# Latent attention of a Perceiver layer: value blocks as matmul weights, softmax sums by matmuls with ones, reciprocal by logarithm and exponential

### Which function is being tuned?

```python
def global_latent_attn(x, wq, w_kv_down, w_k_up, w_v_up, wo):   # H = 16 heads, KVH = 4 groups, HD = 16
    q = split_heads(x @ wq, H)
    latent = x @ w_kv_down
    k = split_heads(latent @ w_k_up, KVH)
    v = split_heads(latent @ w_v_up, KVH)
    q, k = (rope(q, BASE_G), rope(k, BASE_G))
    q, k = (qk_norm(q), qk_norm(k))
    k, v = (repeat_kv(k), repeat_kv(v))
    return merge_heads(sdpa(q, k, v, causal)) @ wo
...
x = x + cross_attention(layernorm(x), ctx)      # 64 queries, 1601 keys, 256 features
h = layernorm(x)                                # what follows is L0_attn
h = h + global_latent_attn(rmsnorm(h, norm1_w), ...)
h = h + local_gqa_attn(rmsnorm(h, norm2_w), ...)   # same shapes; 64 tokens lie in its window
x = x + h
x = x + top1_mixture_of_8_experts(layernorm(x))
```

### Which lines change?

Operands swapped, sums and reciprocal in the transposed layout.

Before, the exponentials are the weights (128 columns) and the values with their ones move (34 columns). The output has queries on the partitions; VectorE takes the reciprocal of the sums and multiplies, TensorE transposes, and ScalarE copies the result to SBUF. After, the values are the weights (32 columns, `v_bd`), written to one of four groups of 32 output partitions, and the exponentials move (128 columns). A second matmul per group has a block of ones as weights (`one_bd`), so that its output holds each head's sum on all 16 feature rows. ScalarE computes exp(-ln(sum)) from that output, and VectorE multiplies the two into the SBUF tile that the output projection reads. The transpose and the copy are gone. Fillers go from 3 + 1 to 2.

```diff
@@ -197,12 +197,13 @@
         ms_h, ln_h, r_h = (sb(n, [P, NH]) for n in ("ms_h", "ln_h", "r_h"))
         qn = sb("qn", [P, HC, 2 * DH])
         kn = sb("kn", [P, 2, GL, 2 * DH])
-        v_one = sb("v_one", [P, GL, 2, VW])
+
+        v_bd, one_bd = sb("v_bd", [P, GL, 2, DH]), sb("one_bd", [P, 2, DH])
 
         kq_t = sb("kq_t", [P, 3 * P])
         q_t = kq_t[:, P:3 * P].rearrange("p (i q) -> p i q", i=2)
         e_s = sb("e_s", [P, REP, 2 * NQ])
-        ol_rec, ol_n, ol_t = sb("ol_rec", [P, HC]), sb("ol_n", [P, HC, DH]), sb("ol_t", [P, P])
+        ol_log, ol_rec, ol_t = (sb(n, [P, P]) for n in ("ol_log", "ol_rec", "ol_t"))
         lg, ex, hit = (sb(n, [P, E]) for n in ("lg", "ex", "hit"))
         neg_l, lsum, lrec, first = (sb(n, [P, 1]) for n in ("neg_l", "lsum", "lrec", "first"))
         wgt, wgt_s = sb("wgt", [P, E]), sb("wgt_s", [P, E])
...
@@ -259,8 +260,7 @@
 
 
         turn_ps, qk_ps, v_ps, sl_ps = bank[0], bank[1], bank[2][:, 0:P], banks[:, 4:8, 0:2 * NQ]
-        ol_ps = bank[3][:, 0:REP * 2 * VW].rearrange("p (h f) -> p h f", h=REP)
-        att_ps, ot_ps, kt_ps = bank[1], bank[2][:, P:2 * P], bank[2][:, 2 * P:4 * P]
+        att_ps, sums_ps, ol_ps, kt_ps = bank[1], bank[2][:, P:2 * P], bank[3][:, 0:P], bank[2][:, 2 * P:4 * P]
         logits_ps, experts_ps, wgt_ps, fold_ps = bank[2], bank[4:8], bank[3], bank[1]
 
         def raw_part(n):
@@ -340,11 +340,12 @@
             pool.tensor_copy(mask_b[:], const[:, C_MASK:C_FOLD]).then_inc(small_ready, 1)
             pool.memset(qn[:], 0.0).then_inc(ones_set, 1)
             pool.memset(kn[:], 0.0).then_inc(ones_set, 1)
-            pool.memset(v_one[:], 0.0).then_inc(ones_set, 1)
-            pool.wait_ge(ones_set, 3)
+            pool.memset(v_bd[:], 0.0).then_inc(ones_set, 1)
+            pool.memset(one_bd[:], 0.0).then_inc(ones_set, 1)
+            pool.wait_ge(ones_set, 4)
             for f in range(2):
-                pool.memset(v_one[f * NQ:(f + 1) * NQ, :, f, DH:VW], 1.0).then_inc(ones_set, 1)
-                pool.wait_ge(ones_set, 4 + f)
+                pool.memset(one_bd[f * NQ:(f + 1) * NQ, f], 1.0).then_inc(ones_set, 1)
+                pool.wait_ge(ones_set, 5 + f)
             pool.memset(ones[:].bitcast(F32), 1.0).then_inc(ones_ready, 1)
             pool.memset(bv_wo[:], 0.0).then_inc(ones_ready, 1)
 
@@ -645,21 +646,31 @@
                             ins = pe.matmul(sl_ps[tok, i, :], kq_t[at, tok], q_t[at, :, tok],
                                             start=False, stop=True, skip_group_check=True)
                     ins.then_inc(sl_full, 1)
-                keep_clock(1)
+                keep_clock(1, bank[1])
+
 
                 pe.wait_ge(vone_ready, n)
                 if L == 0:
-                    pe.wait_ge(ones_set, 3)
-                for r in range(2):
-                    pe.wait_ge(el_ready, 2 * L + r + 1)
+                    pe.wait_ge(ones_set, 6)
+                turned = [(ol_ps, lambda g: v_bd[:, g], ol_full), (sums_ps, lambda g: one_bd[:], sums_full)]
+
+                def weigh_latent(r, into):
+                    out, weights, full = into
                     for g in range(GL):
-                        ins = pe.matmul(ol_ps[:, 2 * g + r], e_s[:, GL * r + g, :], v_one[:, g].rearrange("p f d -> p (f d)"),
-                                        start=True, stop=True)
-                ins.then_inc(ol_full, 1)
-                keep_clock(3, bank[1])
-                pe.wait_ge(oln_ready, n)
-                pe.transpose(ot_ps[:, 0:P], ol_n[:].rearrange("p h d -> p (h d)"), ident).then_inc(ol_turned, 1)
-                keep_clock(1, bank[1])
+                        at = slice(32 * (2 * g + r), 32 * (2 * g + r + 1))
+                        ins = pe.matmul(out[at], weights(g).rearrange("p f d -> p (f d)"), e_s[:, GL * r + g, :],
+                                        start=True, stop=True, skip_group_check=True)
+                    if r == 1:
+                        ins.then_inc(full, 1)
+
+                outputs, sums = turned
+                pe.wait_ge(el_ready, 2 * L + 1)
+                weigh_latent(0, sums)
+                weigh_latent(0, outputs)
+                pe.wait_ge(el_ready, 2 * L + 2)
+                weigh_latent(1, sums)
+                weigh_latent(1, outputs)
+                keep_clock(2, bank[1])
                 pe.wait_ge(olt_ready, n)
                 pe.wait_ge(wo_centred, 6 + 2 * L)
                 for e in range(2):
@@ -811,12 +822,12 @@
                 act.wait_ge(scale_ready, n)
                 act.wait_ge(v_lat_full, n)
                 if L == 0:
-                    act.wait_ge(ones_set, 5)
+                    act.wait_ge(ones_set, 6)
                 else:
                     act.wait_ge(ol_full, L)
                 for f in range(2):
                     tok = slice(f * NQ, (f + 1) * NQ)
-                    ins = act.activation(v_one[tok, :, f, 0:DH], v_ps[tok, 0:GL * DH].rearrange("p (g d) -> p g d", g=GL),
+                    ins = act.activation(v_bd[tok, :, f], v_ps[tok, 0:GL * DH].rearrange("p (g d) -> p g d", g=GL),
                                          ACT.Copy, scale=scale[tok, L:L + 1])
                 ins.then_inc(vone_ready, 1)
                 act.wait_ge(ms_h_ready, n)
@@ -830,8 +841,11 @@
                         act.wait_ge(ol_full, L)
                     act.activation(e_s[:, GL * r:GL * (r + 1)],
                                    sl_ps[:, GL * r:GL * (r + 1), :], ACT.Exp, scale=DH ** -0.5).then_inc(el_ready, 1)
-                act.wait_ge(ol_turned, n)
-                act.activation(ol_t[:], ot_ps[:, 0:P], ACT.Copy).then_inc(olt_ready, 1)
+                act.wait_ge(sums_full, n)
+                turns[0] += 1
+                act.activation(ol_log[:], sums_ps, ACT.Ln).then_inc(act_step, 1)
+                act.wait_ge(act_step, turns[0])
+                act.activation(ol_rec[:], ol_log[:], ACT.Exp, scale=-1.0).then_inc(rec_ready, 1)
             token_scale(2, x2c, 1.0 / D, eps(0, P))
             act.wait_ge(negl_ready, 1)
             act.activation(ex[:], lg[:], ACT.Exp, bias=neg_l[:], accum_out=lsum[:]).then_inc(ex_ready, 1)
@@ -996,9 +1010,8 @@
                 dve.wait_ge(q_turned, n)
                 dve.tensor_copy(kq_t[:, 2 * P:3 * P], turn_ps[:, P:2 * P]).then_inc(qt_ready, 1)
                 dve.wait_ge(ol_full, n)
-                o = bank[3][:, 0:REP * 2 * VW].rearrange("p (h d) -> p h d", d=VW)
-                link(dve.reciprocal(ol_rec[:], o[:, :, DH]))
-                dve.tensor_tensor(ol_n[:], o[:, :, 0:DH], ol_rec[:].unsqueeze(2).to_broadcast([P, HC, DH]), ALU.mult).then_inc(oln_ready, 1)
+                dve.wait_ge(rec_ready, n)
+                dve.tensor_tensor(ol_t[:], ol_ps, ol_rec[:], ALU.mult).then_inc(olt_ready, 1)
                 dve.wait_ge(att_full, n)
                 att, att_mean, last = att_ps[:, 0:D], att_ps[:, D:DM], mean_sum[:, n:n + 1]
                 if L == 0:
```

More of the change, by code:

```diff
@@ L251, in perceiver @@
             sem(n) for n in ("kn_ready", "qn_ready", "k_turned", "q_turned", "qt_ready", "kt_ready"))
-        sl_full, el_ready, ol_full, oln_ready, ol_turned, olt_ready, att_full = (
-            sem(n) for n in ("sl_full", "el_ready", "ol_full", "oln_ready", "ol_turned", "olt_ready", "att_full"))
+        sl_full, el_ready, sums_full, rec_ready, ol_full, olt_ready, att_full = (
+            sem(n) for n in ("sl_full", "el_ready", "sums_full", "rec_ready", "ol_full", "olt_ready", "att_full"))
         logits_full, negl_ready, ex_ready, wgt_ready, wgt_turned, wgt_t_ready = (
```

### What does the profiler show before the change?

The page is one execution under the profiler, slowest core; times in us unless marked ns, Lnnn a source line. Parts: engine busy times, 40 slices in busy tenths (PEclk is TensorE's granted clock), DMA queues, the critical chain, the costliest instruction groups (busy, mean ns, idle before and its releaser), DMA issues.

```text
span 93.5 us, 2465 instructions; the slowest of 8 cores (92.6 to 93.5 us)
## 1 busy us (share of the span) xinstructions
PE 85.0 (91%) x1044; PEld 57.8 (62%) x1044; DVE 42.1 (45%) x100; ACT 41.9 (45%) x93; POOL 36.7 (39%) x57
## 2 busy tenths in 40 slices
PE   5997787999999969899999999999989999999970
PEld 2334655879789859777778888753535363535420
DVE  0216457883679592044493080064522343225910
ACT  5220747704452664967537566603731272124020
POOL 3130095899700008998999980000400240012000
PEclk9999999999999999999999999999999999999999
DMA  1989999999700000000000000000000000000001
GB/s 33 192 224 320 261 262 291 371 372 308 266 28 0 0 0 0 7 0 7 0 7 4 7 4 7 0 0 7 0 0 0 0 4 0 7 0 0 0 0 28
DMA packets 3051, 7.05 MB, mean 75 GB/s; under 512 B 280, under 2 KB 1760, under 8 KB 2912
## 3 DMA queue, kind: packets, MB, share of 16 engines
q1 hardware_dynamic: 3040, 6.90, 24.9%
HBM read 6.83 MB, written 0.07 MB: 74 GB/s over the span
## 4 chain that ended last, share of the span: by engine, by line
PE 67%; DVE 13%; DMA 6%; ACT 5%; issue 2%; POOL 1%; SPq 1%; DVEq 0%
PE banks L508 11%; PE banks L459 9%; PE banks L533 7%; PE banks L445 7%; DMA wk<-wk_dram 6%; PE banks L473 5%; PE banks L407 4%; PE banks L684 4%; DVE maxima L898 3%; PE banks L518 3%; PE banks L667 2%; PE banks L656 2%; PE banks L620 2%; PE banks L485 1%; POOL ctx_lo L316 1%
## 5 line engine op out<-in xcount | busy, mean ns | idle before, releaser
L898 DVE TENSOR_REDUCE maxima<-banks 128x2 f32<-128x896 f32 (+2 forms) x16 | 15.3, 988 | 8.0 <-PE banks L473 8.0
L780 ACT ACTIVATE probs<-banks 128x1024 f32<-128x1024 f32 (+1 forms) x14 | 13.5, 963 | 7.6 <-PE banks L518 7.6
L407 PE MATMUL banks<-ident_b 128*128 128x512 bf16 x38 | 11.1, 382 | 0.0
L316 POOL TENSOR_TENSOR ctx_lo<-raw,ctx_hi 128x448 fp32r<-128x448 f32 (+2 forms) x6 | 6.0, 1020 | 8.9 <-ACT ctx_hi L718 8.9
L733 ACT ACTIVATE k_hi<-banks,const 128x448 fp32r<-128x448 f32 (+2 forms) x8 | 4.8, 596 | 9.7 <-PE banks L445 9.7
L533 PE MATMUL banks<-probs,v 128*17 128x64 f32 (+1 forms) x416 | 8.3, 220 | 0.3 <-ACT probs L780 0.3
L459 PE MATMUL banks<-w_hi,ctx_hi 128*128 128x256 f32 (+1 forms) x26 | 7.8, 300 | 0.6 <-DVE w_lo L920 0.6
L885 DVE SCALAR_TENSOR_TENSOR k_lo<-banks,const,k_hi 128x448 fp32r<-128x448 f32 (+2 forms) x8 | 5.1, 636 | 6.0 <-ACT k_hi L733 6.0
L533 PEld LDWEIGHTS banks<-probs,v 128*17 128x17 f32 (+1 forms) x416 | 6.1, 97 | 2.3 <-issue 1.3
L407 PE MATMUL banks<-warm 128*128 128x512 bf16 x19 | 6.6, 514 | 1.0 <-DVE warm L861 1.0
L459 PE MATMUL banks<-w_lo,ctx_hi 128*128 128x256 f32 (+1 forms) x26 | 7.3, 282 | 0.0
(11 more groups left out here) (174 smaller groups left out, 163.1 us busy)
## 6 DMA issues: line engine op xcount, KB each, us to landing
ew<-expert_w_dram SPq DMA_DIRECT2D x1, 2048.0 KB, 15.1
raw<-ctx_t_dram SPq DMA_DIRECT2D x2, 448.0 KB, 8.1
wo_pad<-wo_dram SPq DMA_DIRECT2D x1, 512.0 KB, 11.8
raw<-ctx_t_dram SPq DMA_DIRECT2D x1, 449.0 KB, 10.5
lqkv<-l_wqkv_dram SPq DMA_DIRECT2D x1, 384.0 KB, 10.9
raw<-ctx_t_dram SPq DMA_DIRECT2D x1, 256.0 KB, 4.3
wk<-wk_dram SPq DMA_DIRECT2D x1, 256.0 KB, 5.9
wq<-wq_dram SPq DMA_DIRECT2D x1, 256.0 KB, 6.3
```

What stands on the lines that cost most here:

```text
L316: pool.tensor_tensor(ctx_lo[:, e, c], raw_part(n)[1][:, e], ctx_hi[:, e, c].bitcast(F32), ALU.subtract).then_inc((lo0_ready, lo1_ready)[e], 1)
L407: pe.matmul(idle, what[:], what[:].unsqueeze(1).to_broadcast([P, 4, P]), start=True, stop=True)
L780: act.activation(probs[s % PR][0:r, :, 0:n].rearrange("p h t i q -> p h t (i q)"), s_bank[0:r, s % SC * 2:s % SC * 2 + 2, 0:n * HALF * NQ] ...
L898: dve.tensor_reduce(maxima[:, c, 2 * f:2 * f + 2, n], max_banks(c, n, f)[:, :, 0:width(n, real=True)], AX.X, ALU.max).then_inc(m_taken, 1)
```

### What were the times without the change?

| | |
|---|---|
| time, median of 3 runs | 95.52 us (95.27 to 95.52) |
| the profiled execution | 95.33 us, span of its slowest core 93.5 us |
| the two attention layers in the span | about 64 to 83.6 us |
| PE busy in 69.60 to 72.50 us | 2.53 of 2.90 us, fillers included |
| granted TensorE clock, every stretch from 59 us on | 1.00 of full (2.4 GHz) |
| ACT, DVE busy over the span | 45%, 45% |

### What was expected?

The prediction took latency of one serial chain as the bound: issue, matmuls, logarithm, exponential, multiplication and handovers sum to 1.84 us against 2.51, saving 0.67 us a layer, 1.35 us for two; likeliest 94.1 us, between 93.6 and 94.8.

### Faster or slower?

New time over old: 0.9868, so faster.

| | before | after |
|---|---|---|
| time, median | 95.46 us (95.27 to 95.52, 4 runs) | 94.22 us (94.08 to 94.25, 4 runs) |
| ratio | | 0.9868, 95% interval 0.9852 to 0.9884 |
| span of the slowest core in the profiled execution | 93.5 us | 92.4 us |

The change makes the kernel 1.24 us faster. One execution of the kernel before among those of the first four experiments took 101.9 us, with a lower granted clock on the cores of one die, and is left out of all ratios.

The account below looks back on a forecast made before the run.

Parts of the forecast that it names:

- One serial chain, so that savings arrive at the end: Both attention layers: one chain through TensorE, ScalarE and VectorE; a microsecond saved there should leave the end.
- The sum of the new stretch: First exponential's end to output projection, each layer: 1.84 us against 2.51 us before.
- The issue: Start of the new stretch, ahead of the matmuls: about 0.1 us.
- six matmuls: New stretch up to the last sums: 0.83 us scaled from the output projection, 0.7 us with its last drain taken off.
- the logarithm to its successor's start: ScalarE in the new stretch: 0.34 us, from a logarithm on ten columns.
- the exponential: ScalarE after the logarithm, on 128 columns: set at the old copy's 0.29 us.
- the product: VectorE's multiplication ending the new stretch: the measured 0.29 us.
- The handovers: Between engine steps of the new stretch: three at 0.04 us each, 0.12 us together.
- the forecast 1.35 us: Gain over both attention layers, from 0.67 us a layer.
- a matmul of 257 columns: Output projection: four such took 1.11 us, so one of 128 columns costs about 0.14 us.
- The strongest way to a slower kernel: Matmuls in different column groups don't overlap: six take 1.65 us, time 96.1 us; slower at 0.03.
- The clock: Granted clock in the changed stretch: expected to stay at 1.00, since the gap without fillers is short.

Follow-up runs that it names:

- the first four experiments: Kernel after with transpose-like product and copy put back, 95.85 us; kernel before with two fillers, 97.14; kernel after with VectorE's reciprocal, 94.68; with 128-column sum weights, 96.08.

### Why the prediction came out right, and where its reasons did not

**What decided the time.** The stretch from the first exponential of the scores to the output projection, once in each attention layer, fell from 2.51 to 1.90 us, and all else in the chain of waits kept its length: 2 x 0.61 = 1.22 us of the 1.24 us measured (95.46 to 94.22 us). The largest part is that the product now lands in the layout that the projection reads, so transpose and copy are gone, 0.67 us a layer. Shorter matmuls on the chain give 0.37 us, and the reciprocal by logarithm and exponential with its handovers takes 0.43 us more than the small reciprocal in the old layout did. With one TensorE pass and one ScalarE copy put back between product and projection, each layer was 0.86 us longer than in the changed kernel, and the time was 95.85 us, 0.49 us over the kernel before.

**One serial chain, so that savings arrive at the end: right.** From the first changed stretch to the second lie 6.74 us before and after, from the second to the last addition 8.53 us in both. No other engine or transfer took the gain back.

**The sum of the new stretch, forecast at 1.84 us, measured at 1.90 us: right in size.** The issue was 0.14 us (forecast 0.1), six matmuls 0.68 us (0.7), the logarithm to its successor's start 0.31 us (0.34), the exponential 0.32 us (0.29), the product 0.30 us (0.29). The handovers took 0.15 us instead of 0.12, because between ScalarE and VectorE there are 0.09 us rather than 0.04. Issue, handovers and exponential were each forecast 0.03 to 0.04 us too short, matmuls and logarithm 0.02 to 0.03 us too long; what remains, 0.06 us a layer, makes the gain 1.22 us in the traces instead of the forecast 1.35 us.

**The matmuls: the number was right, its basis only in part.** The 0.7 us for six matmuls came from a matmul of 257 columns in one of two alternating column halves, scaled by columns, with an estimate for the drain. With neighbours put in the same column group, the eight matmuls of a layer took as long altogether as in alternation (about 0.82 us, by records whose ends are modelled), so alternation isn't what makes them cheap. The Trainium skill, "TensorE: Matmul & The Clock Gate", section "Part 3: Packing small matmuls — row/col tiling", says that matmuls of different tile positions run concurrently and end in the order of issue. The trace agrees with the order in so far as the last sums, moved one place back, were full 0.16 us later (94.53 us); that different positions are what lets matmuls overlap, no run here shows, since neighbours of the same position were no slower in the sum.

The forecast also left out that the last two sums wait for the second exponential, which ends 0.27 us after the first. So the 0.68 us aren't six matmuls in a row, and that the number fits is partly luck. The width of the weights matters: the same sums by weights of 128 columns made the matmuls on the chain 1.01 us longer a layer, and the kernel took 96.08 us, slower than before. It also offers a likely reason why the new matmuls are the shorter ones: the four old ones moved only 34 columns each, but their 128-column weight loads were busy for 0.97 of the 1.05 us. No run parts the loads from the overlap.

**The strongest way to a slower kernel, matmuls that take twice as long for lack of overlap (96.1 us): not met.** The matmuls up to the last sums took 0.68 us, not 1.65.

**Reciprocal on VectorE against logarithm and exponential.** The prediction took the latter as given. With VectorE's reciprocal of all 128 columns in their place the kernel took 94.68 us, 0.68 us under the kernel before; so logarithm and exponential are worth some 0.5 us of the gain, and the new layout pays without them. That reciprocal took 0.96 us (one of 64 columns, from SBUF, 0.545 us). The Trainium skill, "VectorE: DVE Perf Modes", section "First, the fixed hardware budget", has VectorE divide iteratively, with a repeat count of 8. The trace fits a division in several steps: (0.96 - 0.545) / 64 is 6.5 ns a column, while the product of the same 128 columns takes 0.29 us in all.

**The clock: the forecast held, its reason did not.** The prediction expected 1.00 because the gap without fillers is short. The clock was 1.00 from the first changed stretch to the last matmul, but neither the length of a gap nor the idle share explains it. Without any filler in this stretch TensorE was busy 1.11 of 2.30 us, with a gap of 0.95 us ahead of the output projection, and the clock stayed on all eight cores (94.11 us). The old chain with the same two fillers a layer as the change was busy 2.18 of 2.90 us, with gaps of 0.2 and 0.37 us, and on single cores the clock fell to half in the second of these gaps, so that the output projection took 1.98 instead of 1.1 us; that kernel took 97.14 us, although its chain up to the projection kept its length. So the old chain needed more than two fillers, and the new one needs none of its two. Most cores of the same old chain kept their clock with the same work and gaps, so something that differs from core to core has a part in it too. What it is, and what in the old chain's work makes the difference, was not tried and stays open.

### What carries over to other kernels?

In a chain bound by latency, choose the operand that serves as weights so that the output lands in the layout of the next reader: a transpose with its copy was 0.67 us here, and eight matmuls with 32-column weights were cheaper than four with 128-column weights (0.68 us to the last sums against 1.05 us). Issue first what the next engine waits for: with the sums one place further back, and neighbours in one column group, it took 0.16 us more a layer. Where the sums then come on all rows, the reciprocal grows with them: logarithm and exponential on ScalarE took 0.73 us from the last sums to the product, VectorE's reciprocal 0.99 us. Try fillers against the clock one by one on the chip, after each change of the chain: in the old form the kernel with two fewer was 1.8 us slower, in the new form two could go at no cost.

### What did the runs show of the hardware that was not expected?

- The granted clock fell on one or two of the eight cores in each of four executions, not always the same ones (mean clocks of 0.964 to 0.982). Where a trace shows it, it fell in an idle gap of 0.37 us within a stretch in which TensorE was busy 2.18 of 2.90 us. In another chain, with 1.11 of 2.30 us busy and a gap of 0.95 us, it didn't fall on any of the eight cores in four executions. Busy time of TensorE alone didn't tell which.
- Eight f32 matmuls with 32-column weights and 128 moving columns took 0.82 us together, by records whose ends are modelled, whether neighbours shared a column group or not. Two with 128-column weights took 0.68 us, with loads of 0.19 us a record instead of 0.11 us. The matmul records are about equally long in both (0.27 us), so the length of a record doesn't tell at what pace they follow each other.
- An f32 product with the identity as weights left two records and took 0.50 us on the chain, where TensorE's transpose of a 128x128 f32 tile left one and took 0.32 us.
